# A head's output in a linear-attention and expert kernel: all four chunks summed from PSUM by VectorE

**Profiler page.** How to read it: one execution, slowest core, us unless ns; L and a number is a source line. 1 busy time by engine, 2 the same in 40 slices (tenths; PEclk the granted TensorE clock), 3 DMA queues, 4 the chain that set the end, 5 groups by cost and what they waited for, 6 DMA issues and landing times.

```text
span 714.5 us, 13847 instructions
## 1 busy us (share of the span) xinstructions
PE 578.2 (81%) x3384; PEld 490.5 (69%) x3385; DVE 418.0 (59%) x1135; ACT 406.8 (57%) x900; POOL 453.0 (63%) x634
## 2 busy tenths in 40 slices
PE   4898899998999989999888621029999999999900
PEld 3577688886888868869676511029888898989800
DVE  3413787668667785487877863934444444444417
ACT  4335777677766777465687670415555555555500
POOL 0423575556555486675979777836787888878830
PEclk9978999999999999899999955559999999999965
DMA  7301211702001020020392176534766666666669
GB/s 227 96 30 60 73 45 28 270 1 75 0 1 61 1 76 17 20 87 32 100 387 91 66 205 175 203 103 72 114 103 111 105 114 108 106 108 111 92 146 359
DMA packets 57886, 74.70 MB, mean 105 GB/s; under 512 B 7208, under 2 KB 45352, under 8 KB 57840
## 3 DMA queue, kind: packets, MB, share of 16 engines
q1 hardware_dynamic: 43248, 54.71, 24.6%
q0 software_dynamic: 14592, 19.44, 16.4%
HBM read 43.64 MB, written 30.49 MB: 104 GB/s over the span
## 4 chain that ended last, share of the span: by engine, by line
PE 31%; DMA 24%; POOL 19%; issue 12%; DVE 7%; ACT 3%; POOLq 2%; SPq 1%; DVEq 0%; ACTq 0%
DMA ys_dram<-y_sb,y_home 21%; POOL xs_dram L1478 7%; PE ps_m L479 4%; PE ps_m L481 4%; PE ps_m L480 4%; POOL sq_lo L1428 4%; PE ps_q L567 3%; PE ps_d L479 3%; PE ps_d L481 2%; PE ps_d L480 2%; PE ps_q L571 2%; PE ps_q L569 2%; PE ps_m L522 2%; POOL carry_g L320 2%; PE ps_m L543 1%
## 5 line engine op out<-in xcount | busy, mean ns | idle before, releaser
L1547 POOL DMA_INDIRECT ys_dram<-y_sb,y_home x80 | 126.3, 1578 | 29.5 <-issue 29.5
L1428 POOL TENSOR_TENSOR sq_lo<-qe,sq_hi 128x512 fp32r<-128x512 f32 x64 | 82.2, 1284 | 93.6 <-ACT sq_hi L737 93.2
L479 PE MATMUL ps_d<-kvwo,sq_hi 128*128 128x258 f32 x256 | 76.3, 298 | 18.4 <-POOL sq_lo L1428 14.1
L1193 DVE SCALAR_TENSOR_TENSOR qe<-ps_q,bq_sb,qe 128x512 f32<-128x512 f32 x64 | 47.9, 749 | 65.8 <-ACT qe L839 65.3
L1478 POOL DMA_INDIRECT xs_dram<-x_sb,pair_slots x64 | 69.6, 1088 | 16.1 <-issue 14.6
L480 PE MATMUL ps_d<-kvwo,sq_hi 128*128 128x258 f32 x256 | 73.2, 286 | 0.0
L481 PE MATMUL ps_d<-kvwo,sq_lo 128*128 128x258 f32 x256 | 73.1, 285 | 0.0
L983 DVE TENSOR_TENSOR xT_lo<-ps_d,xT_hi 128x256 fp32r<-128x256 f32 x80 | 34.0, 425 | 66.7 <-ACT xT_hi L737 66.7
L479 PEld LDWEIGHTS ps_d<-kvwo,sq_hi 128*128 128x128 f32 x256 | 49.0, 192 | 30.3 <-POOL sq_lo L1428 27.9
L479 PE MATMUL ps_q<-gu_hi,xT_hi 128*128 x160 | 66.1, 413 | 0.0
L837 ACT ACTIVATE qe<-ps_q,nbq_sb 128x512 f32<-128x512 f32 x64 | 43.9, 687 | 34.3 <-PE ps_q L571 34.2
(11 more groups left out here) (207 smaller groups left out, 1809.9 us busy)
## 6 DMA issues: line engine op xcount, KB each, us to landing
xt<-xs_dram SPq DMA_DIRECT2D x80, 136.5 KB, 2.5
gu_raw<-w_gu SPq DMA_DIRECT2D x16, 448.0 KB, 9.3
x_sb<-x_in SPq DMA_DIRECT2D x8, 512.0 KB, 3.8
ys_dram<-wst SPq DMA_DIRECT2D x16, 256.0 KB, 4.0
y_all<-ys_dram SPq DMA_DIRECT2D x16, 256.0 KB, 6.5
dn_raw<-w_down SPq DMA_DIRECT2D x16, 224.0 KB, 5.7
xs_dram<-filler SPq DMA_DIRECT2D x17, 136.5 KB
wst<-wqT SPq DMA_DIRECT2D x8, 256.0 KB, 3.1
```

Source lines behind the costliest of these rows:

```text
L479: pe.matmul(dst, l_hi, r_hi, start=first, stop=False)
L1193: dve.scalar_tensor_tensor(qe[:, g % 2, :], ps_q[:, g % 2, :], bq1_sb[:, g % H:g % H + 1], qe[:, g % 2, :], ALU.add, ALU.max).then_inc(s[" ...
L1428: pool.tensor_tensor(sq_lo[:, g % 2, :], qe[:, g % 2, :], sq_hi[:, g % 2, :].bitcast(F32), ALU.subtract).then_inc(s["sq_lo"], 1)
L1547: pool.indirect_dma_start(ys_dram[(place - 2) % SUMS], bass.IndirectOffsetOnAxis(y_home[:, r:r + 1], 0), y_sb[:, r, :], None, bounds_check ...
```

**Starting point.**

- median of 3 runs: 718.02 us (713.71 to 719.25)
- profiled execution: 716.28 us, span 714.5 us
- TensorE busy: 578.2 us (81%)
- TensorE weight loads: 490.5 us (69%)
- VectorE busy: 418.0 us (59%)
- ScalarE busy: 406.8 us (57%)
- Pool busy: 453.0 us (63%)
- chain that ended last, by engine: TensorE 31%, DMA 24%, Pool 19%, issue 12%, VectorE 7%, ScalarE 3%

**Reference program.**

```python
# B, S, HID = 8, 256, 256; 16 query heads, 4 key heads, D = 128; 16 experts, top 4, I = 224
h = _layernorm(x) * (1 + ca) + sa
# attention (linear, no softmax)
q, k, v = h @ Wq.T + bq, h @ Wk.T + bk, h @ Wv.T + bv
sq, sk = elu_plus_one(q), elu_plus_one(k)
kv = jnp.einsum('bhsd,bhse->bhde', sk, v)
qkv = jnp.einsum('bhsd,bhde->bhse', sq, kv)
k_sum = sk.sum(axis=2)
norm = jnp.einsum('bhsd,bhd->bhs', sq, k_sum)
attn = qkv / (norm[..., None] + EPS)
x = x + ga * (attn.transpose(0, 2, 1, 3).reshape(b, s, H * D) @ Wo.T)
# router and experts
h = _layernorm(x) * (1 + cb) + sb
scores = softmax(h @ router_w.T + expert_bias); top_w, top_idx = top_k(scores, 4)
top_w = top_w / sum(top_w)
act = silu(h @ gate_proj[e]) * (h @ up_proj[e]); out[e] = act @ down_proj[e]
x = x + gb * sum(out[top_idx] * top_w)
```

**Modification.** VectorE's loop of sums runs over four chunks instead of three. ScalarE's `scale3`, which copied chunk 3 from PSUM into `d3` scaled by the reciprocal of the norm, and Pool's `add3`, which added `d3` to the sum, are gone with their two semaphores. The waits that guarded chunk 3's bank and the two copies of `rn` now look at `acc_done`, which counts four a head. `cs`, which had lain inside `d3`, gets memory of its own.

```diff
-            d3 = sb("d3", [P, 2, HID])
+            cs = sb("cs", [P, KT * 4 * B]).ap().rearrange("p (k m b) -> p k m b", m=4, b=B)
...
                 for c in range(PC):
-                    if g and c < 3:
-                        pe.wait_ge(s["acc_done"], 3 * g - 2 + c)
-                    elif g:
-                        pe.wait_ge(s["d3_scaled"], g)
+                    if g:
+                        pe.wait_ge(s["acc_done"], PC * (g - 1) + c + 1)
...
-            def scale3(j, h):
-
-                g = j * H + h
-                act.wait_ge(s["rn_step"], 2 * g + 2)
...
-                act.activation(acc_of(j)[:, 3, :] if h == 0 else d3[:, h % 2, :], ps_d[:, 3, 0:HID], ACT.Copy,
-                               scale=rn[:, g % 2, 3:4]).then_inc(s["d3_scaled"], 1)
...
                     if g + 1 < PAIRS * H:
                         hi(g + 1)
-                    scale3(j, h)
...
                 if g >= 2:
-                    dve.wait_ge(s["d3_scaled"], g - 1)
+                    dve.wait_ge(s["acc_done"], PC * (g - 1))
...
-                for c in range(3):
+                for c in range(PC):
                     dst = acc_of(j)[:, c, :]
                     if h == 0:
                         dve.tensor_scalar(dst, ps_d[:, c, 0:HID], rn[:, r, c:c + 1], None, ALU.mult).then_inc(s["acc_done"], 1)
                     else:
-                        dve.wait_ge(s["acc_done"], 3 * (g - 1) + c + 1)
+                        dve.wait_ge(s["acc_done"], PC * (g - 1) + c + 1)
                         dve.scalar_tensor_tensor(dst, ps_d[:, c, 0:HID], rn[:, r, c:c + 1], dst, ALU.mult, ALU.add).then_inc(s["acc_done"], 1)
...
-            def add3(j, h):
-
-                pool.wait_ge(s["d3_scaled"], j * H + h + 1)
-                if h >= 2:
-                    pool.wait_ge(s["acc3_done"], (H - 1) * j + h - 1)
-                pool.tensor_tensor(acc_of(j)[:, 3, :], acc_of(j)[:, 3, :], d3[:, h % 2, :], ALU.add).then_inc(s["acc3_done"], 1)
...
                     if g + 1 < PAIRS * H:
                         lo(g + 1)
-                    if h >= 2:
-                        add3(j, h - 1)
-                    elif h == 0 and j:
-                        add3(j - 1, H - 1)
```

More of the change, by code:

```diff
@@ L162, in adaln_block @@
             sa_col, ca_col, sb_col, cb_col = (sb(n, [P, KT, B]) for n in ("sa_col", "ca_col", "sb_col", "cb_col"))
-            d3 = sb("d3", [P, 2, HID])
+            cs = sb("cs", [P, KT * 4 * B]).ap().rearrange("p (k m b) -> p k m b", m=4, b=B)
             ga_rows = sb("ga_rows", [P, 2, HID])
-            cs = d3[:, 0, 0:KT * 4 * B].rearrange("p (k m b) -> p k m b", m=4, b=B)
             qe = sb("qe", [P, 2, PT])
@@ L229, in adaln_block @@
             "k_act", "q_neg", "q_exp", "nbq", "bq1", "sk_f", "sk_hi", "sk_lo", "v_hi", "v_lo",
-            "q_ready", "sq_f", "sq_hi", "sq_lo", "d_ready", "rn_step", "acc_done", "d3_scaled", "acc3_done",
+            "q_ready", "sq_f", "sq_hi", "sq_lo", "d_ready", "rn_step", "acc_done",
             "x1_step", "x1_made", "h2_n", "h2_step",
@@ L1232, in last_x1 @@
                 dve.wait_ge(s["ga_in"], j * 16 + 16)
-                dve.wait_ge(s["acc_done"], (j + 1) * (3 * H))
-                dve.wait_ge(s["acc3_done"], (j + 1) * (H - 1))
+                dve.wait_ge(s["acc_done"], (j + 1) * (PC * H))
                 for c in range(PC):
@@ L1440, in x1 @@
                     pool.wait_ge(s["ga_in"], j * 16 + 16)
-                    pool.wait_ge(s["acc_done"], j * (3 * H) + 3 * H)
-                if c == 3:
-                    pool.wait_ge(s["acc3_done"], j * (H - 1) + (H - 1))
+                    pool.wait_ge(s["acc_done"], (j + 1) * (PC * H))
                 x = x_res[:, c, :]
@@ L1523, in _ @@
                         scatter(j - 2, *SENT_AT[h])
-            add3(PAIRS - 1, H - 1)
             scatter(PAIRS - 2, 0, 6)
```

**Outcome.** The edit saved 1.2% of the run time.

| | before | after |
|---|---|---|
| median | 717.5 us, 4 runs (713.71 to 719.25) | 707.01 us, 4 runs (705.65 to 709.42) |
| ratio after / before | | 0.9878, 95% interval 0.9833 to 0.9923 |
| profiled execution, span | 716.28 us, 714.5 us | 709.42 us, 707.6 us |

The change made the kernel faster by 1.2% (the two medians alone lie 10.5 us, or 1.5%, apart). In a second measurement on another occasion the same kernel took 703.22 us beside 714.01 us, a ratio of 0.9843 (0.9785 to 0.9902). A gain of over 1% had been given a chance of 0.14, and one within 1% a chance of 0.77.

The account below looks back on a forecast made before the run. TensorE was taken to bound the middle pairs, Pool about ten heads of the last, then VectorE's chain. Gain -5.0 plus loss 3.3 gave -1.7 us; about 0.5 more off for relu made -2.2, or 715.8 us, range 708.5 to 721.5.

Parts of the forecast that it names:

- ScalarE's copy: Head loops: removing the 0.47 us scaled copy per head gains about 0.5 us where relu no longer queues behind it.
- Pool in the last pair: Last pair: Pool paces about ten heads, its removed 0.74 us addition makes 7.4 us, counted as a 4.5 us gain.
- middle pairs: Middle pairs, 175 to 260 us: TensorE bounds them, so work taken off ScalarE and Pool buys almost nothing.
- Pool ahead of the last pair: First pair: a gain of 0.5 us from removing Pool's addition.
- VectorE's price: Fourth sum, 0.42 us: loses 2.1 us in the last pair, about 1.2 us in last heads of pairs 1 and 2.
- The strongest way to the other side: VectorE's 0.42 us delays half of 64 heads: 13 us less gain of 5, 726 us; slower by over 1%: 0.09.

**Why the prediction had the direction right and the size too small.**

**What made the kernel faster.** Two delays went, at different places. In the last pair Pool was the pacer, idle for `sq_hi` for only 5.4 of 66 us, and without its addition of 0.74 us a head that pair took 58.7 us between the `sq_lo` of head 0 and of head 14 instead of 63.5; with the addition alone put back it took 62.7. In the earlier pairs ScalarE's in-order queue was the pacer for a few heads after each start of a pair: the removed copy waited for the reciprocal, and with the copy alone put back the way from head 3 of the first pair to the last pair took 254.1 us instead of 250.7. Pool's addition was worth 5.7 to 6.0 us in all, ScalarE's copy 4.9 to 5.2, and VectorE's fourth sum cost 4.5. The three sum to a gain of 6.1 to 6.7 us; measured directly, from head 2 of the first pair to the first scatter behind the heads, the profiled executions before and after took 338.2 and 331.2 us, 7.0 us less. By median the kernel gained 10.5 us (0.9878, interval 0.9833 to 0.9923).

The prediction's -2.2 us was short of all of these. That its range of 708.5 to 721.5 us took in the ratio (709.3 us), by 0.8 us, is owed to the range's width and not to the sum.

**Pool in the last pair: right.** The prediction counted ten heads of 0.74 us there, cut to 4.5 us because other engines would soon be the limit. The addition alone was worth 4.0 us there when a slightly shorter one was put back, and 5.1 us when it was left out of the kernel before. (The 4.75 us by which the kernel after gained there are all three steps together.) The cut was right as well: the chain that ended last enters VectorE at head 10 now instead of head 12, and TensorE still waits 4.1 us for `sq_lo` where it had waited 8.3.

**ScalarE's copy: the step that failed.** It was sized at 0.5 us, for its place ahead of a relu, and measured 4.9 to 5.2. The middle pairs had been called bound by TensorE because that engine is busy for 81.92 of 85 us from 175 to 260. That stretch leaves out the start of a pair. From 154.5 to 168 us TensorE was busy for only 11.38 of 13.5 us before; the same work took 12.4 us after, with 11.39 busy:

```profile
154.50:168.00 13.50, 11.38 (x67) 9.21 (x65) 8.96 (x23) 10.68 (x22) 11.35 (x13) 1.00 0.15 42
```
```profile
154.00:166.40 12.40, 11.39 (x69) 9.51 (x68) 10.63 (x27) 10.58 (x21) 10.40 (x11) 1.00 0.10 32
```

Nor was the copy's price its 0.47 us. In the kernel before ScalarE sat idle for 0.91 us ahead of it at head 1 of pair 1, with the next pair's layer norm behind it, which without the copy started right behind `sq_hi`:

```profile
159.61 0.64 ACT L737 ACTIVATE sq_hi<-qe 128x512 fp32r<-128x512 f32 x1 [0.24 <-DVE qe L1193]
161.16 0.47 ACT L859 ACTIVATE d<-ps_d,rn 128x256 f32<-128x256 f32 x1 [0.91 <-DVE rn L1205]
161.53 1.01 ACT L747 ACTIVATE vf<-ps_m,sa_col,ca_col 128x256 f32<-128x256 f32 x2
```

The prediction had the total of this in its trace and did not use it: ScalarE waited 21.4 us for the reciprocal ahead of 41 copies between 180 and 420 us. Most of that cost nothing, but the copy's price in all was ten times what was counted. How much of it is the wait and how much the duration was not run separately; at this head the timelines give 0.94 and 0.51 us.

**Pool ahead of the last pair: 0.5 us counted, 1.3 measured**, and elsewhere. The 0.5 us were put into the first pair, where from head 3 on the addition put back cost nothing; it cost some 0.5 us each at the starts of the next two pairs, where Pool also scales and adds the previous pair's result, and the rest near the end of the third.

**VectorE's price: right in place, a quarter too small.** Five sums of 0.42 us in the last heads and three in the routing heads of the middle pairs made 3.3 us; 4.5 were measured by leaving the fourth sum out (2.9 ahead of the last pair, 0.5 in it, 1.1 behind). The middle pairs cost 2.9 instead of 1.2: some 1.1 us at the end of each (heads 15 and 0), and 0.4 at head 1 of pair 2. The strongest way to the other side, stalls in half of the heads for 13 us, did not come about.

**Behind the heads nothing was forecast, and something moved.** The last scatter came 9.2 us earlier but the span ended 6.9 us earlier. Scatters took 1.30 to 1.70 us beside VectorE's splits of weights into high and low parts (two operands in SBUF), and 0.96 ahead of them. Two of the kernel before:

```profile
448.58 0.96 POOL L1478 DMA_INDIRECT xs_dram<-x_sb,pair_slots  x1 [0.30 <-issue]
...
456.09 1.70 POOL L1478 DMA_INDIRECT xs_dram<-x_sb,pair_slots  x1 [0.31 <-issue]
```

The Trainium skill, page "SBUF — State Buffer", section "SBUF: two separate sides", says that a VectorE operation with two SBUF inputs and a GpSimd operation that reads SBUF lock each other out of one pair of ports. The 1.70 us agree with that, if the scatter's reading of its slots is such an operation. It does not explain all: in the kernel after the scatters from 455.2 us on took 0.96 us although VectorE's splits ran to 463.5, and this made up nearly all of the 2.9 us between the offsets of the first and the last scatter. Beside those short scatters every second split took 0.74 us instead of 0.68, so there it was VectorE that gave way. What decides which of the two gives way was not tested. Of the expert stage, from last scatter to end, 243.8 us before stand against 246.1 and 242.6 in the two profiled executions after, so nothing there is put down to the change.

**What stays open.** The medians gained 10.5 and 10.8 us, more than the 7.0 us of the heads. The clock's fall in pair 2, worth 3.2 us, came in one of two profiled executions of the kernel after; whether it comes less often with the change can't be told from so few traces. The granted clock of the other executions points that way. Of the 13 executions of before that go with the 703.22 us, the two with the highest mean clock (0.913 and 0.914) took 709.47 and 710.23 us, and the five at 0.905 or less 714.55 to 718.64; the kernel after's four lay between 702.58 and 703.40 us. Against the two the gain is 6.3 to 7.0 us, that of the heads. So the rest of the medians' gain may be falls of the clock that the kernel before had more often in that set. A mean over the span doesn't say where the clock fell, so this is not shown.

**What to carry to other kernels.**

Price a step on an in-order engine by its duration plus the wait ahead of it wherever ready work stands behind it; the idle time that a row lists before a group is the upper bound of that part. Look for the pacer in each stretch with its own kind of work, the starts of the loops above all: a long window with TensorE 96% busy was taken for the whole of the middle pairs and left out a stretch of 13.5 us in which it was 84% busy, and which comes back with every pair that prepares a next one. Replacing a step on each of two engines that pace somewhere by one on a third engine can pay where the third is mostly not at the head of the chain: here 4.5 us were paid for some 11.

**What the runs showed of the hardware that was not expected.**

In the middle of dense work TensorE's granted clock halved for 6.8 us in one of two profiled executions of the same kernel, at a price of 3.2 us. Of the eight traces of this study three have it near 284 to 292 us, one has two others, near 170 and 235 us, one has a fall of 3.4 us near 392 us, within the last pair, and three have none before the last head. Where single executions differ by some 3 us, the granted clock is the first thing to compare, and offsets from head to head tell more than spans.
